# One more state in eleven leaves VectorE, and the experts' products follow the order in which their inputs come ready

## The chip, the cores and the metric

The kernel runs on one core of one Trainium2 chip. The metric is the time of one execution on the device in microseconds (us); lower is better.

## What is computed

The reference is one layer of a small network over 8 sequences of 257 rows with 256 channels, T = 2056 rows in all:

```python
h = _L0_tok_ref(...)                      # 256 rows per sequence from a state space kernel
h = concatenate([cls_tok, h], axis=1)     # 257 rows
h = h + _L0_attn_ref(_layernorm(h), ...)  # a Mamba block, 512 inner channels, 16 states
h = h + _L0_ffn_ref(_layernorm(h), w_g, c_fc, c_proj)   # 8 experts, top 2
```

The core of the Mamba block, for each sequence:

```python
def step(h, inp):
    dA_t, dBx_t, C_t = inp
    h = dA_t * h + dBx_t
    y_t = jnp.einsum('bdn,bn->bd', h, C_t)      # sum over the 16 states
    return (h, y_t)
```

The core of the experts (each takes at most CAP = 642 rows, in the kernel 6 tiles of 112 slots):

```python
h = jax.nn.gelu(jnp.einsum('ecd,edf->ecf', exp_batches, c_fc), approximate=False)
exp_out = jnp.einsum('ecf,efd->ecd', h, c_proj)
```

## The kernel before

Every engine's program is written out by hand; semaphores order the engines among each other, and an engine runs its own instructions in the order written. There are three blocks one after the other: the state space kernel, "mamba" and "experts". The change touches the last two.

**mamba.** A group is one sequence (8 groups), a step n is one of the 16 states (NS). All engines walk the steps alike (`steps`): in step n they do the work of state n of this group (`scan`), what is left of the group before (`finish`) and what prepares the next group (`project`). For state n:

- GpSimd multiplies the input by B (`bx_of`, L702), two instructions, two states ahead.
- TensorE transposes that into PSUM (`to_channels`, L1036, 8 transposes), one state ahead.
- ScalarE takes the exponential of the decay (`da_of`, L795, 4 instructions), one state ahead.
- VectorE runs the recurrence (`scan_of`, L925, 4 instructions of 128x256).
- TensorE transposes the states back to rows of time (`to_time`, L1052, 4 transposes for each half c of the rows) into bank 4 (c = 0) and bank 5 (c = 1). It does so in step n + 1, ahead of `to_channels` of n + 2.
- The sum over states, scaled by C, is formed there. Half c = 0 is always VectorE's (`add_of`, L940, in step n + 1, after that step's scan). Half c = 1 of the even states is VectorE's too; of the 8 odd states it is ScalarE's, which writes the scaled product to a buffer (`cy_of`, L814, in step n + 1 after the exponentials of that step), and GpSimd adds it up (`yp_of`, L710, in step n + 2). At the group's end GpSimd adds the two partial sums.

TensorE may not overwrite bank 5 before its last reader is done: `to_time` of n waits for `cy_ready` after an odd state and for `y1_added` after an even one.

The steps also hold the projections of the next group. In step 5 ScalarE loads another function table, evaluates SiLU four times (`xc`, L848, and `zs`, L851, in turn, each `zs` from a PSUM bank that TensorE fills at L1086) and loads the first table again; TensorE does the products for the second `zs` (L1086) and for `xd` (L1092) in its step 5, each only when the shared bank P_BANK has been read.

**experts.** VectorE routes the rows: it forms one-hot matrices (`rid`, `rw`, L1380), TensorE multiplies them (L1549), and VectorE gets the row numbers `idx` (L1404) and later the weights `wslot`. GpSimd gathers an expert's rows by indirect DMAs, three tiles to a half (`rows`, L1506). Products are made from two parts each (a high part and the rest): ScalarE writes the high part of the rows (`rows_high`, L1279), VectorE the low one (`rows_low`, L1421); of the weights GpSimd writes the high part (L1482) and VectorE the low one (`w1_low` L1427, `w2_low` L1432). `up` (L1577) forms 16 hidden units per expert (8 blocks f of channels, 2 halves h of the slots, 322 and 320 wide, f outermost), 6 matmuls each; ScalarE applies GELU twice (L1291 the high part, L1292 the whole), VectorE subtracts (`hidden_low`, L1442). `down` (L1588) then makes 6 tiles of output, 24 matmuls each, VectorE scales and accumulates them (`outputs`, L1453), and GpSimd scatters them (`put`). Expert e + 1's rows are transposed on TensorE (`rows_in`, L1563) between tiles of `down(e)`. `up(e)` begins when all rows of e are there in both parts; `down(e)` begins when all 16 units are there in both:

```python
pe.wait_ge(w2_split, 2 * (e + 1))
pe.wait_ge(h_split, 16 * (e + 1))
```

Of the kernel before, what the change touches and what calls it, by code (L numbers as in the profile page):

```python
# [23 lines left out]
P = 128  # L24
# [24 lines left out]
def vit_tower_kernel(nc, x, s4, cls, w_in, dpar, dtw_row, w_xp, w_out, ln_rows, w_g, c_fc, c_proj,  # L49
                     ident_in, tri_in, iota_in, tok_in, out):  # L50
    ctx = ExitStack()
    with ctx:
# [455 lines left out]
        with stage:  # L508
# [63 lines left out]
            NY1, NYP = NS // 2, NS // 2 - 1  # L572
# [104 lines left out]
            def _(pool):  # L677
# [27 lines left out]
                def yp_of(g, s, n):  # L705
                    if n % 2 and n > 1:
                        i = n // 2
                        pool.wait_ge(cy_ready, NY1 * g + i + 1)
                        wait(pool, yp_added, NYP * g + i - 1)
                        g_.tensor_tensor(yp[:, s, :], yp[:, s, :], cy[:, i % 2, :], ALU.add).then_inc(yp_added, 1)  # L710
# [73 lines left out]
            def _(act):  # L784
# [14 lines left out]
                def cy_of(g, s, n):  # L799
# [6 lines left out]
                    if n % 2:  # L806
                        i = n // 2
# [92 lines left out]
            def _(dve):  # L900
# [30 lines left out]
                def add_of(g, s, n):  # L931
                    it = g * NS + n
                    for c in range(CH):
                        if n == 0 or (c == 1 and n % 2):
                            continue
# [3 lines left out]
                        dve.wait_ge(done, it if c == 0 else NY1 * g + n // 2)  # L939
# [83 lines left out]
            def _(pe):  # L1023
# [16 lines left out]
                def to_time(g, s, n):  # L1040
                    it = g * NS + n
                    pe.wait_ge(scanned, 2 * (it + 1))
                    for c in range(CH):

                        if c == 0:
                            wait(pe, y0_added, it)
                        elif n % 2:
                            pe.wait_ge(y1_added, NY1 * g + n // 2 + 1)
                        else:
                            wait(pe, cy_ready, NY1 * g + n // 2)  # L1050
# [118 lines left out]
        with stage:  # L1169
# [48 lines left out]
            ht = sa("ht", [P, 4, CAP // 2 + 1])  # L1218
# [31 lines left out]

            @block.sync
            def _(sp):
# [9 lines left out]
                load(0)  # L1262
                with sp.Fori(1, NE) as e:
# [4 lines left out]
            def _(act):  # L1268
# [4 lines left out]
                def rows_high(e):  # L1273
                    for i in range(4):
# [6 lines left out]
                def gelu(e):  # L1281
                    for f in range(KF):
                        for h in range(2):
                            i = 2 * f + h
                            act.wait_ge(up_ready, 16 * e + i + 1)
                            wait(act, h_split, 16 * e + i - 3)
                            if i == 0:
                                apart(act)
                                wait(act, down_ready, SLOT_M * e)
                            n = HALVES[h].stop - HALVES[h].start  # L1290
                            a(hts[:, 0, f, HALVES[h]], bank[2 + i % 4][:, 0:n], ACT.Gelu).then_inc(h_high, 1)  # L1291
                            a(ht[:, i % 4, 0:n], bank[2 + i % 4][:, 0:n], ACT.Gelu).then_inc(gelu_done, 1)  # L1292
# [4 lines left out]
                rows_high(0)  # L1297
# [6 lines left out]
            def _(dve):  # L1304
# [84 lines left out]

                step(v.tensor_tensor(pw[:, :, :], pw[:, :, :], keep[:, :, :], ALU.mult))  # L1390
# [8 lines left out]

                dve.wait_ge(rid_done, 1)
                found = bank[2][:, 0:2 * NCOL].rearrange("p (e s m) -> p e s m", e=NE, s=2)
                step(v.tensor_scalar(far[:, :, :], found[:, :, 0, :], -64.0, float(NO_ROW), ALU.mult, ALU.add))
                v.tensor_tensor(idx[:, :, :], far[:, :, :], found[:, :, 1, :], ALU.subtract).then_inc(idx_ready, 1)  # L1404
# [29 lines left out]
                def hidden_low(e):  # L1434
                    for f in range(KF):
                        if f in (3, 5):
                            w2_low(e, f // 2 - 1)
                        for h in range(2):
                            i = 2 * f + h
                            dve.wait_ge(gelu_done, 16 * e + i + 1)  # L1440
                            n = HALVES[h].stop - HALVES[h].start
# [228 lines left out]
```

## Time and profile before

| what | value |
|---|---|
| time, median of 3 runs | 1089.93 us (1089.67 to 1091.38) |
| the profiled execution's own time | 1092.51 us, its span 1090.7 us |
| TensorE, VectorE busy over the span | 783.9 us, 847.0 us |
| ScalarE, GpSimd busy over the span | 492.9 us, 657.3 us |
| recurrence (L925) runs from / to | 157.4 / 735.1 us |
| first `up` / end of the last `down` | 812.3 / 1086.0 us |

The profile lists the busy time of each engine, groups of instructions by line and shape with the mean length of one and with the idle time just before them, and the chain of work that ended last. Instructions of one engine overlap a little (one ends after the next has begun), so that what an instruction costs a full engine is the distance of starts, which is read from the timeline. In the tables PE is TensorE, DVE is VectorE, ACT is ScalarE, POOL is GpSimd; PEclk is the granted clock of TensorE as a share of 2.4 GHz.

### The profile page before, as it was taken

How to read it: one execution, taken by the hardware profiler on the slowest of the kernel's cores; microseconds unless marked ns; L12 is line 12 of the kernel's file. 1: busy time of each engine (PE TensorE's matmuls, PEld its weight loads, DVE VectorE, ACT ScalarE, POOL GpSimd, SP SyncE). 2: the span in 40 equal slices, each digit the busy share in tenths (PEclk: the TensorE clock that was granted, in tenths of full speed). 3: DMA queues.
4: the chain of work that ended last, by engine and by line, in shares of the span. 5: the costliest groups of instructions: out<-in, count | busy, mean ns of one | idle time of the engine just before them, and what ended most of it. 6: DMA issues, size and time to landing. Idle time of an engine off the chain costs nothing. (4 is left out here: it accounts for less than half of the span.)

```text
span 1090.7 us, 18861 instructions
## 1 busy us (share of the span) xinstructions
PE 783.9 (72%) x5998; PEld 706.3 (65%) x5998; DVE 847.0 (78%) x1480; ACT 492.9 (45%) x1116; POOL 657.3 (60%) x710
## 2 busy tenths in 40 slices
PE   0554637778687697788787866663259999999997
PEld 0544426566676576667666755652149999999997
DVE  7995239999999999999999999892855565465652
ACT  2101247655656565566656666440014443244431
POOL 4862145665766848658657667643163767677673
PEclk9995669898898897987988989896559999999999
DMA  4001100000001001001010010000223332432310
GB/s 135 11 31 44 37 0 29 1 1 30 20 2 49 2 10 38 1 20 29 4 47 4 1 40 1 11 11 10 87 84 108 85 119 86 129 117 92 118 46 24
DMA packets 36563, 46.68 MB, mean 43 GB/s; under 512 B 14118, under 2 KB 27324, under 8 KB 36226
## 3 DMA queue, kind: packets, MB, share of 16 engines
q1 hardware_dynamic: 29570, 33.07, 9.4%
q0 software_dynamic: 6912, 12.66, 3.9%
q8 instruction: 36, 0.59, 0.2%
q14 instruction: 45, 0.37, 0.1%
HBM read 33.57 MB, written 11.81 MB: 42 GB/s over the span
## 5 line engine op out<-in xcount | busy, mean ns | idle before, releaser
L925 DVE TENSOR_TENSOR_SCAN hs<-da,h,bank 128x256 f32<-128x256 f32 x512 | 339.0, 721 | 10.9 <-PE bank L1036 8.9
L1052 PE MATMUL bank<-ident,hs 128*128 128x128 f32 x1024 | 164.5, 308 | 119.5 <-DVE yt L940 115.4
L1052 PEld LDWEIGHTS bank<-ident,hs 128*128 128x128 f32 x1024 | 131.0, 158 | 150.9 <-DVE hs L925 126.8
L795 ACT ACTIVATE da<-dt,neg_a 128x256 f32<-128x256 f32 x512 | 215.0, 504 | 1.1 <-issue 1.0
L702 POOL TENSOR_SCALAR bx<-dtxt,bc 128x512 f32<-128x512 f32 x256 | 186.1, 745 | 14.4 <-ACT dtxt L880 11.3
L1036 PE MATMUL bank<-ident,bx 128*128 128x128 f32 x1024 | 161.0, 310 | 5.6 <-POOL bx L702 5.6
L1588 PE MATMUL bank<-w2s,hts 128*112 128x256 f32 x1152 | 140.0, 281 | 12.0 <-DVE hts L1442 10.6
L1036 PEld LDWEIGHTS bank<-ident,bx 128*128 128x128 f32 x1024 | 142.2, 164 | 7.7 <-issue 4.2
L1588 PEld LDWEIGHTS bank<-w2s,hts 128*112 128x112 f32 x1152 | 135.4, 175 | 14.0 <-issue 14.0
L940 DVE SCALAR_TENSOR_TENSOR yt<-bank,bc,yt 128x512 f32<-128x512 f32 x176 | 123.4, 726 | 2.0 <-PE bank L1052 2.0
L1577 PE MATMUL bank<-xes,w1s 128*128 128x322 f32 (+1 forms) x768 | 118.0, 315 | 1.2 <-DVE xes L1421 1.2
L1577 PEld LDWEIGHTS bank<-xes,w1s 128*128 128x128 f32 x768 | 116.8, 193 | 1.5 <-issue 1.5
L814 ACT ACTIVATE cy<-bank,bc 128x512 f32<-128x512 f32 x56 | 38.5, 687 | 136.9 <-PE bank L1052 136.6
L1442 DVE TENSOR_TENSOR hts<-ht,hts 128x322 fp32r<-128x322 f32 (+1 forms) x128 | 75.5, 621 | 31.6 <-ACT ht L1292 31.1
L710 POOL TENSOR_TENSOR yp<-yp,cy 128x512 f32<-128x512 f32 x56 | 71.5, 1277 | 46.4 <-ACT cy L814 46.4
L1453 DVE SCALAR_TENSOR_TENSOR eo<-bank,wslot,acc 112x256 f32<-112x256 f32 x48 | 23.1, 482 | 93.5 <-PE bank L1588 90.1
L1519 POOL DMA_INDIRECT out<-eo,idx x48 | 50.8, 1057 | 66.0 <-DVE eo L1453 56.4
L1291 ACT ACTIVATE hts<-bank 128x322 fp32r<-128x322 f32 (+1 forms) x128 | 56.4, 440 | 62.1 <-PE bank L1577 47.5
L1506 POOL DMA_INDIRECT xr<-xt_scr,idx x48 | 50.8, 1057 | 34.2 <-issue 33.6
L1086 PE MATMUL bank<-xnt,win 128*128 128x256 f32 x256 | 67.1, 409 | 3.1 <-ACT xin L841 1.8
L1513 POOL DMA_INDIRECT acc<-out,idx x48 | 60.0, 1249 | 13.5 <-issue 13.5
L1279 ACT ACTIVATE xes<-bank 128x336 fp32r<-128x336 f32 x32 | 12.9, 450 | 120.6 <-PE bank L1563 120.4
(230 smaller groups left out, 1193.4 us busy)
## 6 DMA issues: line engine op xcount, KB each, us to landing
w<-in_c_fc SPq DMA_DIRECT2D x8, 1024.0 KB, 5.2
w<-in_c_proj SPq DMA_DIRECT2D x8, 1024.0 KB, 6.0
k_scr<-k_sb SPq DMA_DIRECT2D x8, 256.0 KB, 2.1
k_in<-k_scr SPq DMA_DIRECT2D x64, 32.0 KB, 2.2
x_res<-xn SPq DMA_DIRECT2D x8, 256.0 KB, 2.3
k_res<-k_in SPq DMA_DIRECT2D x8, 256.0 KB, 2.3
out<-h SPq DMA_DIRECT2D x8, 256.0 KB, 2.3
xt_scr<-xt SPq DMA_DIRECT2D x8, 256.0 KB, 2.3
```

The costliest lines, as they stand in the source:

```text
L702: g_.tensor_scalar(bx[:, n % 4, c, :], dtxt[:, s, c, :], bc[:, s, c, n + 1:n + 2], 1.0, ALU.mult, ALU.mult).then_inc(bx_ready, 1)
L710: g_.tensor_tensor(yp[:, s, :], yp[:, s, :], cy[:, i % 2, :], ALU.add).then_inc(yp_added, 1)
L795: ins = a(da[:, n % 4, k, :], dt[:, s, k, :], ACT.Exp, scale=neg_a[:, k, n:n + 1])
L925: ins = v.tensor_tensor_scan(hs[:, n % 2, k, :], da[:, n % 4, k, :], bank[2 * (n % 2) + k // 2][:, (k % 2) * GT:(k % 2 + 1) * GT], h0[:, k ...
L940: v.scalar_tensor_tensor(yt[:, s, c, :], bank[4 + c][:, :], scale, yt[:, s, c, :], ALU.mult, ALU.add)\
L1036: last = nc.tensor.transpose(b[:, i * GT + c * P:i * GT + (c + 1) * P], bx[:, n % 4, c, k * P:(k + 1) * P], ident[:, :])
L1052: last = nc.tensor.transpose(bank[4 + c][:, k * P:(k + 1) * P], hs[:, n % 2, k, c * P:(c + 1) * P], ident[:, :])
L1086: last = mm(P_BANK[:, i * GT:(i + 1) * GT], win[:, j, cols], xnt[:, j, :], start=(j == 0), stop=(j == KL - 1))
L1442: v.tensor_tensor(hts[:, 1, f, HALVES[h]], ht[:, i % 4, 0:n], hts[:, 0, f, HALVES[h]], ALU.subtract)\
L1513: g.indirect_dma_start(acc[:, m, :], None, out_rows, at(e, m), bounds_check=T - 1, oob_is_err=False).then_inc(acc_in, 16)
L1577: last = mm(bank[2 + i % 4][:, 0:n], w1s[:, w, j, f * P:(f + 1) * P], xes[:, x, j, HALVES[h]], start=(step == 0), stop=(step == len(produc ...
L1588: product = mm(bank[6 + m % 2][0:SLOT_P, 0:L], hts[:, x, f, m * SLOT_P:(m + 1) * SLOT_P], w2s[:, w, f, :], start=(step == 0), stop=(step = ...
```

## The change

**In mamba**, half c = 1 goes the way over ScalarE and GpSimd for 11 states, named in `APART`, instead of the 8 odd ones: the states 4, 8 and 12 are added. VectorE does the other four. Waits are counted anew.

**In experts**: the halves of the slots are 336 and 306 wide instead of 322 and 320, so that the first half is just the first three tiles. Expert 0 starts `up` with the rows of the first half alone, makes its 8 units of the first half first, and takes in the second half's rows after 5 units (`SECOND_ROWS`). `down` waits in parts: for 15 high parts at its start, for 15 low parts before its last 8 matmuls of tile 0, for all low parts at tile 3; its products with the hidden units' low part come last (`DOWN_PARTS`). VectorE computes `idx` ahead of the preparation of the weights instead of behind it. The queue of SP holds the loads of expert 1 until expert 0's rows are there.

```diff
+            APART = (1, 3, 4, 5, 7, 8, 9, 11, 12, 13, 15)
...
-                    if n % 2:
-                        i = n // 2
+                    if n in APART:
+                        i = APART.index(n)
                         act.wait_ge(ht_ready, 2 * (g * NS + n) + 2)
...
-                        if n == 0 or (c == 1 and n % 2):
+                        if n == 0 or (c == 1 and n in APART):
                             continue
...
-            HALVES = [slice(0, CAP // 2 + CAP // 2 % 2), slice(CAP // 2 + CAP // 2 % 2, CAP)]
+            HALVES = [slice(0, PITCH // 2), slice(PITCH // 2, CAP)]
 
             PARTS = [(0, 0), (0, 1), (1, 0)]
+            DOWN_PARTS = [(0, 0), (1, 0), (0, 1)]
...
+            def hidden_units(e):
+
+                if isinstance(e, int) and e == 0:
+                    return [(f, h) for h in range(2) for f in range(KF)]
+                return [(f, h) for f in range(KF) for h in range(2)]
+            SECOND_ROWS = 5
...
                 load(0)
+                sp.wait_ge(rows1, 48)
                 with sp.Fori(1, NE) as e:
...
                 def up(e):
+                    first = isinstance(e, int) and e == 0
                     pe.wait_ge(w1_split, KL * (e + 1))
-                    pe.wait_ge(x_split, 4 * (e + 1))
...
+                    pe.wait_ge(x_split, 4 * e + (2 if first else 4))
+                    for i, (f, h) in enumerate(hidden_units(e)):
+                        if first and i == SECOND_ROWS:
+                            rows_in(0, (2, 3))
+                        if first and i == KF:
+                            pe.wait_ge(x_split, 4)
...
                 def down(e, last=False):
                     pe.wait_ge(w2_split, 2 * (e + 1))
-                    pe.wait_ge(h_split, 16 * (e + 1))
+                    pe.wait_ge(h_high, 16 * e + 15)
                     for m in range(SLOT_M):
                         wait(pe, eo_taken, SLOT_M * e + m - 1)
-                        products = [(f, w, x) for w, x in PARTS for f in range(KF)]
+                        if m == SLOT_M // 2:
+                            pe.wait_ge(h_split, 16 * (e + 1))
+                        products = [(f, w, x) for w, x in DOWN_PARTS for f in range(KF)]
                         for step, (f, w, x) in enumerate(products):
+                            if m == 0 and step == 2 * KF:
+                                pe.wait_ge(h_split, 16 * e + 15)
```

ScalarE around step 5 of a group. In each list `da` x4 are the exponentials of one step, `cy` the scaled copy of bank 5, `xin` the copy ahead of the convolution. Before:

```order
L795 ACTIVATE da<-dt,neg_a 128x256 x8
L814 ACTIVATE cy<-bank,bc 128x512
L841 ACTIVATE xin<-bank 128x2x256
L795 ACTIVATE da<-dt,neg_a 128x256 x4
L65 ACT_TABLE_LOAD
L848 ACTIVATE xc<-cv 128x512
L851 ACTIVATE zs<-bank 128x512
L848 ACTIVATE xc<-cv 128x512
L851 ACTIVATE zs<-bank 128x512
L65 ACT_TABLE_LOAD
L795 ACTIVATE da<-dt,neg_a 128x256 x4
L814 ACTIVATE cy<-bank,bc 128x512
```

ScalarE at the same place in the changed kernel:

```order
L801 ACTIVATE da<-dt,neg_a 128x256 x8
L820 ACTIVATE cy<-bank,bc 128x512
L847 ACTIVATE xin<-bank 128x2x256
L801 ACTIVATE da<-dt,neg_a 128x256 x4
L820 ACTIVATE cy<-bank,bc 128x512
L65 ACT_TABLE_LOAD
L854 ACTIVATE xc<-cv 128x512
L857 ACTIVATE zs<-bank 128x512
L854 ACTIVATE xc<-cv 128x512
L857 ACTIVATE zs<-bank 128x512
L65 ACT_TABLE_LOAD
L801 ACTIVATE da<-dt,neg_a 128x256 x4
```

The copy of state 4 now stands between the exponentials of step 5 and the table load; the same happens in steps 9 and 13, without a table load there.

VectorE in the routing, from the last `rid` to the first `rw`, before:

```order
L1380 TENSOR_TENSOR rid<-oh,tval 128x768
L1390 TENSOR_TENSOR pw<-pw,keep 128x34
L1392 CAST wpb<-pw 128x34
L1393 TENSOR_TENSOR wrest<-pw,wpb 128x34
L1394 CAST wpb<-wrest 128x34
L1395 TENSOR_TENSOR wpart<-wrest,wpb 128x34
L1396 CAST wpb<-wpart 128x34
L1397 TENSOR_TENSOR wval<-wpb,oht 128x612
L1403 TENSOR_SCALAR far<-bank 128x48
L1404 TENSOR_TENSOR idx<-far,bank 128x48
L1380 TENSOR_TENSOR rw<-oh,wval 128x1296 x2
```

VectorE at the same place in the changed kernel:

```order
L1397 TENSOR_TENSOR rid<-oh,tval 128x768
L1409 TENSOR_SCALAR far<-bank 128x48
L1410 TENSOR_TENSOR idx<-far,bank 128x48
L1412 TENSOR_TENSOR pw<-pw,keep 128x34
L1414 CAST wpb<-pw 128x34
L1415 TENSOR_TENSOR wrest<-pw,wpb 128x34
L1416 CAST wpb<-wrest 128x34
L1417 TENSOR_TENSOR wpart<-wrest,wpb 128x34
L1418 CAST wpb<-wpart 128x34
L1419 TENSOR_TENSOR wval<-wpb,oht 128x612
L1397 TENSOR_TENSOR rw<-oh,wval 128x1296 x2
```

`far` and `idx` went ahead of the seven instructions that prepare the weights.

TensorE from the last product of the routing to the first units of expert 0, before:

```order
L1549 MATMUL bank<-rw,ohp 128x144 x34
L1563 MATMUL bank<-ident,xr 128x112 x12
L1577 MATMUL bank<-xes,w1s 128x322 x6
L1577 MATMUL bank<-xes,w1s 128x320 x6
L1577 MATMUL bank<-xes,w1s 128x322 x6
```

TensorE at the same place in the changed kernel, up to `down(0)`:

```order
L1565 MATMUL bank<-rw,ohp 128x144 x34
L1579 MATMUL bank<-ident,xr 128x112 x6
L1596 MATMUL bank<-xes,w1s 128x336 x30
L1579 MATMUL bank<-ident,xr 128x112 x6
L1596 MATMUL bank<-xes,w1s 128x336 x18
L1596 MATMUL bank<-xes,w1s 128x306 x48
L1611 MATMUL bank<-w2s,hts 112x256 x48
```

The second half's 6 transposes went behind the first 30 matmuls of `up(0)`.

## Rows read from the trace of the kernel before

**Rows 1.** Stages: us, busy of PE, PEld, DVE, ACT, POOL, PEclk, DMA (mamba).

```profile
161.00:734.00 573.00, 429.83 (x2708) 371.64 (x2706) 556.82 (x937) 346.76 (x754) 375.36 (x429) 0.88 0.05 17
```

**Rows 2.** Page, costliest groups: out<-in, shapes, xcount, busy us, mean ns, idle before.

```profile
L940 DVE SCALAR_TENSOR_TENSOR yt<-bank,bc,yt 128x512 f32<-128x512 f32 x176 | 123.4, 726 | 2.0 <-PE bank L1052 2.0
...
L814 ACT ACTIVATE cy<-bank,bc 128x512 f32<-128x512 f32 x56 | 38.5, 687 | 136.9 <-PE bank L1052 136.6
L710 POOL TENSOR_TENSOR yp<-yp,cy 128x512 f32<-128x512 f32 x56 | 71.5, 1277 | 46.4 <-ACT cy L814 46.4
```

**Rows 3.** Timeline of VectorE, steps 13 and 14: start, us, instruction.

```profile
361.93 2.64 DVE L925 TENSOR_TENSOR_SCAN hs<-da,h,bank 128x256 f32<-128x256 f32 x4
364.50 1.38 DVE L940 SCALAR_TENSOR_TENSOR yt<-bank,bc,yt 128x512 f32<-128x512 f32 x2
365.80 2.65 DVE L925 TENSOR_TENSOR_SCAN hs<-da,h,bank 128x256 f32<-128x256 f32 x4
...
369.01 2.64 DVE L925 TENSOR_TENSOR_SCAN hs<-da,h,bank 128x256 f32<-128x256 f32 x4
```

**Rows 4.** Timeline of the same group around step 5, all engines.

```profile
319.97 1.28 ACT L65 ACT_TABLE_LOAD   x1
...
322.96 1.04 PE L1052 MATMUL bank<-ident,hs 128*128 128x128 f32 x8
...
324.71 1.89 PE L1086 MATMUL bank<-xnt,win 128*128 128x256 f32 x8
...
325.54 0.63 ACT L848 ACTIVATE xc<-cv 128x512 f32<-128x512 f32 x1 [1.78 <-DVE cv L967]
...
327.37 1.91 PE L1092 MATMUL bank<-xc,wxp 128*33 128x256 f32 x8 [0.76 <-ACT zs L851]
...
328.55 1.71 ACT L795 ACTIVATE da<-dt,neg_a 128x256 f32<-128x256 f32 x4
...
336.25 2.65 DVE L925 TENSOR_TENSOR_SCAN hs<-da,h,bank 128x256 f32<-128x256 f32 x4
```

**Rows 5.** A stretch at the lower clock, columns as in rows 1.

```profile
356.00:360.00 4.00, 3.30 (x16) 2.93 (x15) 4.00 (x7) 0.00 (x0) 4.00 (x4) 0.50 0.00 0
```

**Rows 6.** Timeline of TensorE in that stretch: `to_time`.

```profile
358.28 1.94 PE L1052 MATMUL bank<-ident,hs 128*128 128x128 f32 x8 [0.70 <-DVE yt L940]
```

**Rows 7.** The chain that ended last, in order of time (start, us), expert 3's turn.

```profile
916.89 14.37 PE bank L1577 x96
932.71 5.86 PE bank L1588 x48
```

**Rows 8.** Timeline of ScalarE at the end of the same `up`.

```profile
930.39 0.44 ACT L1291 ACTIVATE hts<-bank 128x322 fp32r<-128x322 f32 x1
```

**Rows 9.** The same chain at the start of the experts.

```profile
804.42 5.19 DMA xr<-xt_scr,idx
...
812.28 16.39 PE bank L1577 x96
...
830.48 5.83 PE bank L1588 x48
```

**Rows 10.** Timeline of all engines from the routing to the start of the experts.

```profile
792.04 0.18 DVE L1390 TENSOR_TENSOR pw<-pw,keep 128x34 f32<-128x34 f32 x1
...
792.18 0.82 PE L1549 MATMUL bank<-rid,ohp 128*128 128x96 bf16 x8 [1.18 <-DVE rid L1380]
...
794.50 0.20 DVE L1404 TENSOR_TENSOR idx<-far,bank 128x48 uint32<-128x48 f32 x1
...
802.03 2.36 DVE L1427 TENSOR_TENSOR w1s<-w,w1s 128x1024 fp32r<-128x1024 f32 x2
...
805.43 2.08 POOL L1482 TENSOR_SCALAR w2s<-w 128x1024 fp32r<-128x1024 f32 x2
```

**Rows 11.** The recurrence's line by itself: duration ns min/median/max.

```profile
L925 DVE TENSOR_TENSOR_SCAN hs<-da,h,bank x512: 708/719/749, 157.4 to 734.4; 128x256 f32<-128x256 f32 x171
```

**Rows 12.** `hidden_low` by itself from 917 to 926 us, same columns.

```profile
L1442 DVE TENSOR_TENSOR hts<-ht,hts x9: 480/484/2834, 918.9 to 925.8; 128x322 fp32r<-128x322 f32 x5, 128x320 fp32r<-128x320 f32 x4
```

More of the change, by code:

```diff
@@ L571, in vit_tower_kernel, with added_before @@
                 pe=dict(xnt=1, inproj=(2, 3, 4, 5), xd=5, dtv=(6, 7), bc=9, dtxt=(12, 13), ygt=(1, 1), out=4, xtt=9, logit=10))
-            NY1, NYP = NS // 2, NS // 2 - 1
+            APART = (1, 3, 4, 5, 7, 8, 9, 11, 12, 13, 15)
+            NAP = len(APART)
+            NY1, NYP = NS - NAP, NAP - 1
+            def added_before(n):
+                return sum(m not in APART for m in range(n))
             block = stage.enter_context(nc.Block("mamba"))
@@ L1271, in _, with rows_high @@
                 a(ee[:, :], ee[:, :], ACT.Exp).then_inc(ee_ready, 1)
[L1273 to L1274 removed]
+                def rows_high(e, turns=range(4)):
+                    for i in turns:
                         act.wait_ge(tr_ready, 4 * e + i + 1)
@@ L1281, in gelu @@
                 def gelu(e):
[L1282 to L1292, printed above, removed]
+                    for i, (f, h) in enumerate(hidden_units(e)):
+                        if isinstance(e, int) and e == 0 and i == SECOND_ROWS:
+                            rows_high(0, (2, 3))
+                        act.wait_ge(up_ready, 16 * e + i + 1)
+                        wait(act, h_split, 16 * e + i - 3)
+                        if i == 0:
+                            apart(act)
+                            wait(act, down_ready, SLOT_M * e)
+                        n = HALVES[h].stop - HALVES[h].start
+                        a(hts[:, 0, f, HALVES[h]], bank[2 + i % 4][:, 0:n], ACT.Gelu).then_inc(h_high, 1)
+                        a(ht[:, i % 4, 0:n], bank[2 + i % 4][:, 0:n], ACT.Gelu).then_inc(gelu_done, 1)
                     if not (isinstance(e, int) and e == NE - 1):
@@ L1567, in up @@
                 def up(e):
+                    first = isinstance(e, int) and e == 0
                     pe.wait_ge(w1_split, KL * (e + 1))
-                    pe.wait_ge(x_split, 4 * (e + 1))
-                    for f in range(KF):
-                        for h in range(2):
-                            i = 2 * f + h
-                            wait(pe, gelu_done, 16 * e + i - 3)
-                            n = HALVES[h].stop - HALVES[h].start
-                            products = [(j, w, x) for w, x in PARTS for j in range(KL)]
-                            for step, (j, w, x) in enumerate(products):
-                                last = mm(bank[2 + i % 4][:, 0:n], w1s[:, w, j, f * P:(f + 1) * P], xes[:, x, j, HALVES[h]],
-                                          start=(step == 0), stop=(step == len(products) - 1))
-                            last.then_inc(up_ready, 1)
+                    pe.wait_ge(x_split, 4 * e + (2 if first else 4))
@@ new lines, in up @@
+                    for i, (f, h) in enumerate(hidden_units(e)):
+                        if first and i == SECOND_ROWS:
+                            rows_in(0, (2, 3))
+                        if first and i == KF:
+                            pe.wait_ge(x_split, 4)
+                        wait(pe, gelu_done, 16 * e + i - 3)
+                        n = HALVES[h].stop - HALVES[h].start
+                        products = [(j, w, x) for w, x in PARTS for j in range(KL)]
+                        for step, (j, w, x) in enumerate(products):
+                            last = mm(bank[2 + i % 4][:, 0:n], w1s[:, w, j, f * P:(f + 1) * P], xes[:, x, j, HALVES[h]],
+                                      start=(step == 0), stop=(step == len(products) - 1))
+                        last.then_inc(up_ready, 1)
```

50 lines of the change are left out of this document (26 added, 24 removed).

## The prediction

> **What bounds the kernel now.** I read the busy times by stage first, then the costliest groups, then the timeline of one group of sequences, and for the experts the chain of waits. In mamba VectorE is busy 556.8 of 573 us, TensorE 429.8, ScalarE 346.8, GpSimd 375.4 [rows 1]: VectorE is full, and what leaves it shortens the stage as long as nobody else comes late. In the experts the chain runs on TensorE without a break, but for a gap of 1.45 us between `up` and `down` (916.89 + 14.37 = 931.26, `down` starts at 932.71) [rows 7]. Ahead of the first `up` it runs over the gather of the second half's rows, which took 5.19 us from 804.42, and `up(0)` starts at 812.28 [rows 9]. So there are three places with three different limits.
>
> **Mamba: what is removed.** Three additions of 128x512 (states 4, 8, 12) leave VectorE in each of 8 groups, 24 of its 176. Their mean is 726 ns [rows 2], but starts overlap, so I take the distance of starts: step 13 with two additions lasts 365.80 - 361.93 = 3.87 us, step 14 with one 369.01 - 365.80 = 3.21 us [rows 3]. One addition is worth 0.66 by this pair, and 365.80 - 364.50 = 1.30 for two gives 0.65. **24 x 0.65 = 15.6 us**.
>
> **Mamba: what is added.** ScalarE gets 24 copies of 687 ns (16.5 us), GpSimd 24 additions of 1277 ns (30.6 us) [rows 2]. ScalarE comes to 363 us and GpSimd to 406 us of a stage of 557: neither becomes the bound by its sum. What matters is order, since each blocks on its own queue.
>
> Step 5 is the tight place. ScalarE now holds the copy of state 4 between the exponentials and the table load that used to start at 319.97; `to_time` of state 4 ends only at 322.96 + 1.04 = 324.00 [rows 4]. Behind the waiting copy stand the table load, four SiLUs, the second load and the exponentials of step 7. New times: copy 324.05 to 324.65, table load (1.28) to 325.95, `xc` (0.63) and `zs` (0.6, like it) to 327.2. Before, the second `xc` started at 325.54, so ScalarE is now some 2 us late. TensorE's second `zs` product, which ran at 324.71, waits for that copy: 327.2 to 329.1 (1.89 us). `zs` 329.15 to 329.75, then `xd` (1.91) to 331.7, `to_time` (1.04) to 332.75, `to_channels` of state 7 (1.04) to 333.8. Needed by VectorE's step 7, which started at 336.25 and, an addition lighter, will ask at 335.6 [rows 4]: 1.8 us to spare. The exponentials of step 7, at 328.55 before, come after the second table load at 331.1 and end at 332.8, 2.8 us early. So the block costs nothing at the higher clock, because VectorE's own step 5 is long (conv, residual, statistics).
>
> Steps 9 and 13 put a copy of about 0.6 us ahead of other ScalarE work. In step 13 the first bank 5 transposes of the next state can start after VectorE's first addition and must wait for the copy instead of for VectorE's second addition, which takes as long. I find no one who comes late: step 13 becomes 3.21 us like step 14, which runs without idle time of VectorE today [rows 3]. TensorE's need in a step is 2 x 1.04 at the higher clock.
>
> At the lower clock that changes. The granted clock is 0.50 (1.2 GHz) in 356 to 360 [rows 5], and there eight transposes take 1.94 us [rows 6], so two sets take 3.9 us, more than a step of 3.21. VectorE had no idle time in that stretch (4.00 of 4.00) [rows 5] since its steps 11 and 12 are not both short. TensorE had waited before that stretch (the 0.70 us in rows 6 is one of its waits); in the new step 5 it waits from 324.9 to 327.2. If 1.2 GHz holds through step 5 to 7, the four pieces above (1.89, 1.91, 1.04, 1.04) take 5.9 us more, less 1.8 to spare: 4.1 us a group. If it holds for half of them, 3.0 - 1.8 = 1.2 us. Bounds: 0 to 4.1 a group; I take 0, since the stage's mean grant is 0.88 [rows 1] and these pieces are back to back work.
>
> GpSimd's additions fall into steps 6, 10 and 14. There it waits for others today (46.4 us ahead of `yp` alone) [rows 2]. Could they slow VectorE? The 512 recurrences lasted 708 to 749 ns [rows 11] although GpSimd was busy two thirds of the stage, so at most 0.04 us each: nothing.
>
> The Trainium skill (Perfetto Trace Analysis, Optimizing Scalar/DVE Operations) says that GpSimd and VectorE share a read port, so that moving work between those two might not help. Taken at its hardest, each of the 24 additions would hold VectorE for its own length. Another page of the Trainium skill (SBUF — State Buffer, Who interferes with whom) limits this to VectorE instructions with two inputs in SBUF or in a two-port mode; the recurrence reads only one from SBUF, and its narrow spread agrees.
>
> **Experts: the gap between `up` and `down`.** `down` will ask for 15 high parts instead of all low ones. The 15th was written at 930.39 + 0.44 = 930.83, ahead of the end of `up` at 931.26 [rows 7, 8]. Its low part is an instruction of about 0.48 us (median) behind a second GELU as long as the first (0.44), so by about 931.8, and is asked for after 16 of 24 matmuls (16 x 5.86 / 48 = 1.95 us, 933.2). The last low part is asked for at tile 3, 9 us on. So the gap goes: 1.45 us in each of experts 1 to 7, **10.1 us**. Next in line is TensorE itself. The 336 and 306 columns sum to the same 642. GpSimd's period is shorter than TensorE's even then, and its transfers move with the outputs; I cost them at nothing.
>
> **Experts: the start.** `idx` was written at 794.50; seven instructions from 792.04 stood ahead of it [rows 10]. The product that it needs ends at 793.0, so `idx` comes at about 793.4, 1.1 us earlier, and what stood ahead is 1.1 us later: `w1_low(0)` at 803.1 to 805.5 instead of 802.03 to 804.4. The gathers go out 1.1 us earlier, and the first half's three land by about 801.6. The loads of expert 1 no longer run beside the second half's, which took 5.19 us for the last tile [rows 9]. That tile is no longer waited for ahead of `up(0)`. What is late next is VectorE: `w1_low(0)`, then the low part of the first half's rows (2 x 0.45), so `up(0)` at **806.4**, 5.9 us earlier.
>
> Against it: GpSimd's high part of `w2` (2.08 us, at 805.43 behind the last gather) [rows 10] moves to 804.3 and so beside `w1_low(0)`. In the trace an instruction of VectorE of this kind (both inputs in SBUF) that normally takes 0.48 took 2.83 us at 918.9, 2.35 more [rows 12], when the same GpSimd pair ran. So `up(0)` may come at 808.5. The Trainium skill (SBUF — State Buffer, Who interferes with whom) states the lock for such a pair; the trace agrees. Between 806.4 and 808.5 I take the middle, 807.5.
>
> `up(0)` itself: 16.39 us [rows 9], plus six transposes that now lie inside it (0.8 us). Against the 14.37 us of a later expert [rows 7] the first lost 2.0 us to the lower clock, and I let it lose them again. It ends at 807.5 + 17.2 = 824.7, and `down(0)` follows without its gap, against 830.48: **5.8 us** (bounds 4.8 to 6.9).
>
> **The sum.** -15.6 - 10.1 - 5.8 = **-31.5 us**. The profiled execution took 1092.5 us, so it would take 1061.0; it stands 2.6 us above the median of 1089.93, so the median comes to **1058.4 us**.
>
> **Rivals.**
> (a) TensorE's clock eats part of mamba's gain: 1.2 us in each of 7 groups, 8.4 us back, 1066.8. For it: the new waits in step 5 and the lower clock of rows 5. Against it: 1.8 us to spare.
> (b) The gap stays or only moves into tile 0 of `down` (the low parts are later than I read): 10.1 us back, 1068.5. Against it: 1.5 us between writing and asking. That the start does not move either (the change does not do what it says) belongs here: 5.8 more, 1074.
> (c) GpSimd's additions hold VectorE: at the hardest 24 x 1.277 = 30.6 us back, 1089.0, no change. Against it: rows 11.
> (d) **Slower**: in mamba 1.2 GHz holds from step 5 to 7 in each group (4.1 us x 7 = 28.7) and again in steps 12 to 14, where three steps of 3.21 meet two transposing sets of 1.94 each: 3 x 0.67 = 2.0 us x 7 = 14. That gives 1058.4 + 42.7 = 1101. It decides for slower once a group loses over 31.5 / 7 = 4.5 us. Against it: TensorE is busy 75% of the stage and the mean grant is 0.88.
>
> **How the numbers follow.** Forecast (1055 to 1062) 0.72; (a), 1062 to 1070, 0.13; (b) 0.06; (c) in full 0.03; (d) 0.03; faster than 1055, 0.03. The range from 1053 to 1070 holds the forecast, its bounds (start 4.8 to 6.9, clock up to 1.6 a group) and (a) and most of (b). A measurement of this kernel can tell about 0.2% from no change. Faster by over 0.2%: 0.94, within 0.2%: 0.03, slower 0.03.
>
> **What would show it.** Right: VectorE at over 97% of a mamba stage some 15 us shorter, with about 152 additions by VectorE and 80 copies to `cy`; no new idle time of VectorE ahead of the recurrence; the first matmul of `down` directly behind the last of `up` in the chain; `up(0)` starting 4 to 6 us earlier against the last recurrence. Wrong: new idle time of VectorE that ends with L1036 or L1052 at steps 6, 7 or 13 to 15 and more time at a clock of 0.50 would show (a) or (d); recurrences of over 0.8 us would show (c); a wait inside tile 0 of `down`, (b).

## The result and the profile after

Side by side on one chip the kernel before took 1090.66 us (median; 1089.67 to 1091.44) and the changed kernel **1065.4 us** (1061.68 to 1066.48): a ratio of 0.9767, 95% interval 0.9752 to 0.9782, or 25 us faster. The profiled execution took 1066.48 us, its span 1064.7 us. The forecast was 31.5 us.

First most of the mamba stage, columns as in [rows 1]; the stretch ends 5 us ahead of the last recurrence, so its length is not the stage's.

```profile
161.00:723.00 562.00, 415.25 (x2677) 353.03 (x2675) 547.44 (x902) 359.26 (x776) 401.80 (x451) 0.91 0.05 17
```

VectorE is still full (547.4 of 562 us), and the clock of TensorE is not lower but higher, 0.91 instead of 0.88. ScalarE and GpSimd are near the sums that the prediction gave them (363 and 406). But the stage is not 15 us shorter: the first recurrence starts at 156.6 and the last at 728.4 us, 571.8 us apart, where it was 577.0 [rows 11]. **Mamba gained 5.2 us, not 15.6.**

The page's costliest groups of the kernel after (line, engine, out<-in, count, busy us, mean ns, idle before):

```profile
L931 DVE TENSOR_TENSOR_SCAN hs<-da,h,bank 128x256 f32<-128x256 f32 x512 | 339.4, 724 | 10.6 <-PE bank L1042 8.9
...
L716 POOL TENSOR_TENSOR yp<-yp,cy 128x512 f32<-128x512 f32 x80 | 102.2, 1278 | 31.1 <-ACT cy L820 30.9
...
L820 ACT ACTIVATE cy<-bank,bc 128x512 f32<-128x512 f32 x80 | 54.8, 685 | 118.1 <-PE bank L1060 118.1
L946 DVE SCALAR_TENSOR_TENSOR yt<-bank,bc,yt 128x512 f32<-128x512 f32 x152 | 107.9, 727 | 0.3 <-PE bank L1060 0.3
...
L1094 PE MATMUL bank<-xnt,win 128*128 128x256 f32 x256 | 72.1, 432 | 19.5 <-ACT zs L857 17.0
```

The change did what it says: 152 additions instead of 176 [rows 2] and 15.5 us less of them on VectorE. The recurrence is as it was (724 ns, no new idle time). TensorE has a new wait of 17 us, for `zs` at L1094, but VectorE waits for nobody on its account. So VectorE is full, does 15.5 us less of one thing, and is only 5.2 us earlier: something else on VectorE has become longer. It stands among the smaller groups. Groups of VectorE from 150 to 730 us, of before:

```profile
L967 DVE SCALAR_TENSOR_TENSOR cv<-xin,par,cv 128x256 f32<-128x256 f32 x84 | 50.1, 636 | 1.0
L915 DVE TENSOR_SCALAR xt<-h,mv,rstd 128x256 f32<-128x256 f32 x14 | 7.8, 600 | 0.0
```

and of after:

```profile
L973 DVE SCALAR_TENSOR_TENSOR cv<-xin,par,cv 128x256 f32<-128x256 f32 x84 | 57.1, 720 | 1.0
L921 DVE TENSOR_SCALAR xt<-h,mv,rstd 128x256 f32<-128x256 f32 x14 | 13.1, 976 | 0.0
```

The same instructions on the same shapes: the convolution `cv` takes 7.0 us more and the normalised output `xt` 5.3 us more. -15.5 - 1.7 (idle time before the additions, 2.0 to 0.3) + 7.0 + 5.3 = -4.9 us, which is the 5.2 but for 0.3: these four account for the shortfall. Where it happens is in the timeline. One group of the kernel after, VectorE and GpSimd (start, us, instruction):

```profile
317.28 1.26 POOL L716 TENSOR_TENSOR yp<-yp,cy 128x512 f32<-128x512 f32 x1
...
317.80 5.01 DVE L973 SCALAR_TENSOR_TENSOR cv<-xin,par,cv 128x256 f32<-128x256 f32 x6
318.53 1.69 POOL L708 TENSOR_SCALAR bx<-dtxt,bc 128x512 f32<-128x512 f32 x2
...
321.21 1.31 POOL L716 TENSOR_TENSOR yp<-yp,cy 128x512 f32<-128x512 f32 x1 [0.99 <-ACT cy L820]
...
323.53 3.27 PE L1094 MATMUL bank<-xnt,win 128*128 128x256 f32 x8 [2.33 <-ACT zs L857]
...
332.89 2.65 DVE L931 TENSOR_TENSOR_SCAN hs<-da,h,bank 128x256 f32<-128x256 f32 x4
...
341.12 2.18 DVE L921 TENSOR_SCALAR xt<-h,mv,rstd 128x256 f32<-128x256 f32 x2
...
341.85 1.31 POOL L716 TENSOR_TENSOR yp<-yp,cy 128x512 f32<-128x512 f32 x1
```

and of the kernel before:

```profile
320.97 1.28 POOL L710 TENSOR_TENSOR yp<-yp,cy 128x512 f32<-128x512 f32 x1
...
321.48 4.03 DVE L967 SCALAR_TENSOR_TENSOR cv<-xin,par,cv 128x256 f32<-128x256 f32 x6
...
344.47 1.11 DVE L915 TENSOR_SCALAR xt<-h,mv,rstd 128x256 f32<-128x256 f32 x2
...
345.40 1.31 POOL L710 TENSOR_TENSOR yp<-yp,cy 128x512 f32<-128x512 f32 x1
```

Six instructions of the convolution take 4.03 us when the end of one GpSimd addition lies beside their start (320.97) and 5.01 when a second addition lies inside them; the new one (321.21) is that of state 4. In another group of the kernel after the addition of state 4 lies inside them by itself, and in another group of the kernel before none does (one line of each):

```profile
245.05 4.17 DVE L973 SCALAR_TENSOR_TENSOR cv<-xin,par,cv 128x256 f32<-128x256 f32 x6
247.23 1.32 POOL L716 TENSOR_TENSOR yp<-yp,cy 128x512 f32<-128x512 f32 x1 [0.98 <-ACT cy L820]
```

```profile
621.41 3.31 DVE L967 SCALAR_TENSOR_TENSOR cv<-xin,par,cv 128x256 f32<-128x256 f32 x6
```

Of the seven second halves of the convolution, five had an addition (state 3's) beside them before. After, state 4's is in all seven and state 3's beside six. The pair `xt` takes 2.18 us instead of 1.11 when the addition of state 7 starts inside it (341.85) instead of beside its end. Note where VectorE stands: the addition of state 4 belongs to GpSimd's step 6, but it ran while VectorE was still between its recurrences of states 4 and 5. And state 7's addition is none of the three that moved. It meets `xt` in five of the seven groups; what shifted it is not shown.

In the experts, the chain that ended last, in order of time, of the kernel after (it answers to [rows 7] and [rows 9]):

```profile
797.35 3.20 DVE w1s L1443 x2
800.54 0.84 DVE xes L1437 x2
801.39 0.14 issue
801.52 6.59 PE bank L1596 x30
808.11 0.58 PE bank L1579 x6
808.69 9.49 PE bank L1596 x66
818.18 5.61 PE bank L1611 x48
...
900.43 14.12 PE bank L1596 x96
914.55 5.63 PE bank L1611 x48
```

The gather has left the chain; the gap between `up` and `down` is gone (900.43 + 14.12 = 914.55); `up(0)` starts 73.1 us after the last recurrence's start, where it was 77.9. From `up(0)` to the end of the last `down` there were 812.28 to 1085.99 = 273.7 us and are now 801.52 to 1060.00 = 258.5: **15.2 us less**. The whole: 0.8 (the first recurrence is that much earlier; over all the runs below it starts at 154.7 to 157.2, so this is no effect of the change) + 5.2 + 4.8 + 15.2 = 26.0 us, the difference of the two profiled executions (1092.5 - 1066.5).

### The profile page after: what moved, and what is told of

It is laid out like the page before. It is cut to its first block and busy times, and to the rows that moved or that the text cites. A ratio compares the mean times of both kernels' runs of the same rounds, so it can differ in the third digit from the quotient of the medians.

```text
span 1064.7 us, 18935 instructions
## 1 busy us (share of the span) xinstructions
PE 766.9 (72%) x5998; PEld 687.3 (65%) x5998; DVE 849.0 (80%) x1456; ACT 506.1 (48%) x1140; POOL 685.5 (64%) x734
## 5 line engine op out<-in xcount | busy, mean ns | idle before, releaser
L931 DVE TENSOR_TENSOR_SCAN hs<-da,h,bank 128x256 f32<-128x256 f32 x512 | 339.4, 724 | 10.6 <-PE bank L1042 8.9
L1042 PE MATMUL bank<-ident,bx 128*128 128x128 f32 x1024 | 150.9, 297 | 3.3 <-POOL bx L708 3.2
L1042 PEld LDWEIGHTS bank<-ident,bx 128*128 128x128 f32 x1024 | 132.5, 156 | 6.1 <-POOL bx L708 3.4
L716 POOL TENSOR_TENSOR yp<-yp,cy 128x512 f32<-128x512 f32 x80 | 102.2, 1278 | 31.1 <-ACT cy L820 30.9
L1596 PE MATMUL bank<-xes,w1s 128*128 128x306 f32 (+1 forms) x768 | 116.3, 312 | 4.4 <-DVE xes L1437 4.4
L820 ACT ACTIVATE cy<-bank,bc 128x512 f32<-128x512 f32 x80 | 54.8, 685 | 118.1 <-PE bank L1060 118.1
L946 DVE SCALAR_TENSOR_TENSOR yt<-bank,bc,yt 128x512 f32<-128x512 f32 x152 | 107.9, 727 | 0.3 <-PE bank L1060 0.3
L1458 DVE TENSOR_TENSOR hts<-ht,hts 128x336 fp32r<-128x336 f32 (+1 forms) x128 | 77.2, 634 | 29.1 <-ACT ht L1309 28.3
L1308 ACT ACTIVATE hts<-bank 128x336 fp32r<-128x336 f32 (+1 forms) x128 | 56.3, 440 | 63.9 <-PE bank L1596 56.9
L1094 PE MATMUL bank<-xnt,win 128*128 128x256 f32 x256 | 72.1, 432 | 19.5 <-ACT zs L857 17.0
L1535 POOL DMA_INDIRECT out<-eo,idx x48 | 50.6, 1055 | 52.0 <-DVE eo L1469 45.5
L1094 PEld LDWEIGHTS bank<-xnt,win 128*128 128x128 f32 x256 | 52.6, 214 | 31.1 <-ACT zs L857 19.1
L973 DVE SCALAR_TENSOR_TENSOR cv<-xin,par,cv 128x256 f32<-128x256 f32 x96 | 62.4, 690 | 10.2 <-POOL cv L742 9.0
```

Of the source, the lines that this page charges most:

```text
L931: ins = v.tensor_tensor_scan(hs[:, n % 2, k, :], da[:, n % 4, k, :], bank[2 * (n % 2) + k // 2][:, (k % 2) * GT:(k % 2 + 1) * GT], h0[:, k ...
L946: v.scalar_tensor_tensor(yt[:, s, c, :], bank[4 + c][:, :], scale, yt[:, s, c, :], ALU.mult, ALU.add)\
L973: ins = v.scalar_tensor_tensor(cv[:, k, :], xin[:, k, 1 + tap:1 + tap + GT], conv_w[:, k, tap:tap + 1], cv[:, k, :], ALU.mult, ALU.add)
L1042: last = nc.tensor.transpose(b[:, i * GT + c * P:i * GT + (c + 1) * P], bx[:, n % 4, c, k * P:(k + 1) * P], ident[:, :])
L1094: last = mm(P_BANK[:, i * GT:(i + 1) * GT], win[:, j, cols], xnt[:, j, :], start=(j == 0), stop=(j == KL - 1))
L1458: v.tensor_tensor(hts[:, 1, f, HALVES[h]], ht[:, i % 4, 0:n], hts[:, 0, f, HALVES[h]], ALU.subtract)\
```

## The experiments

Which ones pay is a question of what meets what, so a wait on GpSimd, which has slack, brings the time back. **Q**: VectorE is late because what ScalarE and TensorE give it has become later (the longer step 5), and the longer instructions are a side effect. For the experts: what the start pays, and where the unforeseen 4 us come from. Each ratio is against the kernel before on the same chip.

**Each half of the change alone.** First mamba's with the experts of before, then the experts' with mamba of before.

> Mamba's part of the change alone, the experts as before. Theory P (the new GpSimd additions hold two kinds of VectorE instructions at the shared port): the stage saves 24 x 0.65 = 15.6 us and gives back about 7 us in the convolution (L973, 84 instructions from 636 to about 720 ns) and 5 us in the last normalisation (14 instructions from 600 to about 976 ns), so 5 us in all: about 1085.5 against 1090.7. Rival W (the missing gain is lost in the experts' half of the change or where the two meet): the stage saves 15 us here, about 1075.

Measured: ratio 0.9949 (0.9932 to 0.9965), 5.6 us faster; convolution 55.7 us, `xt` 13.1 us. The loss shows without the experts' part.

> The experts' part of the change alone, mamba as before. The traces of before and after put 4.8 us to the start and 15.2 us to the time from the first up to the last down: about 1070.7 by theory P. Rival W: 1090.7 - 10 = 1080 if the experts' part gave back what mamba saved.

Measured: ratio 0.9841 (0.9811 to 0.9872), 17.3 us faster; convolution 48.7 us, `xt` 7.8. I had expected 20 us: in its profile `up(0)` starts 74.3 us after the last recurrence's start, 1.2 later than in the change, for `w1_low(0)` took 4.55 us and not 3.20 (more on this below). The two halves sum to 22.9 us against 25.4 for both; their intervals (1.8 and 3.3 us either way) cover the difference. The shortfall shows in mamba alone, its recurrences 572.7 us apart; an interplay of two or three microseconds could not be seen here.

**GpSimd waits for the convolution.** State 4's addition only after the convolution's second half is done (diffs here are against the changed kernel):

```diff
+                        if n == 4 and not (isinstance(g, int) and g == GROUPS - 1):
+                            pool.wait_ge(conv_ready, 2 * (g + 2))
                         pool.wait_ge(cy_ready, NAP * g + i + 1)
```

> The changed kernel with one wait more: GpSimd's addition of state 4 waits until VectorE's convolution of the next group is over. Theory P: the convolution goes back from 720 to about 636 ns, 7 us of 84 instructions, about 1058.4. Rival Q (VectorE's instructions are longer for another reason, and what GpSimd does later is late for others): no change or slower, 1065 to 1068.

Measured: 1059.72 us, ratio 0.9697 (0.9657 to 0.9737). The recurrences are 564.5 us apart (571.8). The convolution fell to 47.8 us, below the kernel before, for state 3's addition too had shifted out of it in four of seven groups (in two before); `xt` fell to 9.9, though nothing was done for it. The added wait stands on GpSimd for 14.5 us in all. Of the 12.5 us that leave the two groups, 7.3 arrive: the gaps between VectorE's instructions, from the first to the last recurrence, grew by 4.1 us, 1.9 of it ahead of additions and 1.7 ahead of recurrences. VectorE now waits for others a little.

**And state 7's addition for `xt`:**

```diff
+                        if n == 7:
+                            wait(pool, xt_ready, CH * g)
```

> As e3_conv_wait, and GpSimd's addition of state 7 waits until VectorE has normalised the group before (xt). Theory P: these 14 instructions go back from 976 to about 600 ns, 5 us more: about 1053. Rival Q: the wait holds back the instructions behind it on GpSimd (1 + u, the fix of relu), which VectorE's dt waits for; 1058 to 1062.

Measured: 1057.11 us, ratio 0.9663 (0.9631 to 0.9696); `xt` 8.0 us, recurrences 561.3 us apart. Timeline of this kernel, the same place of the group:

```profile
314.32 3.30 DVE L977 SCALAR_TENSOR_TENSOR cv<-xin,par,cv 128x256 f32<-128x256 f32 x6
...
317.79 1.26 POOL L720 TENSOR_TENSOR yp<-yp,cy 128x512 f32<-128x512 f32 x1 [2.27 <-DVE cv L977]
...
335.93 1.22 DVE L925 TENSOR_SCALAR xt<-h,mv,rstd 128x256 f32<-128x256 f32 x2
337.39 1.27 POOL L720 TENSOR_TENSOR yp<-yp,cy 128x512 f32<-128x512 f32 x1 [0.70 <-DVE xt L925]
```

3.30 instead of 5.01, and 1.22 instead of 2.18. The time is not told apart from the run before (I had expected 5 us more); the recurrences are 3.2 us closer. Nothing on ScalarE or TensorE was changed; only GpSimd was made later. That is P and speaks against Q.

**The wait for `xt` alone** separates the two prices:

> The changed kernel with the wait for the normalisation of the group before (xt) ahead of GpSimd's addition of state 7, and no wait for the convolution. Theory P: the 14 instructions of xt go back from 976 to about 600 ns, 5 us of their 13; the convolution stays at 720: ratio about 0.972. If the length of xt came from something else than that addition, 0.977.

Measured: 1063.14 us against 1094.61, ratio 0.9711 (0.9676 to 0.9746); `xt` 8.2 us, convolution 55.7. `xt` comes down by itself and leaves the convolution nearly as it was (57.1). By recurrences, which are 568.6 us apart, it is worth 3.2 us.

**The wait already ahead of state 3's addition** (`n == 3` in the place of `n == 4`, with the wait for `xt`):

> As e4_conv_xt_wait, but the wait for the convolution stands ahead of GpSimd's addition of state 3, so that this addition and the B products behind it (bx) stay out of the convolution too. Theory P: the convolution falls to about 580 ns (3.48 us for six, as in the half that meets no GpSimd addition), 2 to 4 us less than e4: ratio 0.963 to before. Rival Q: bx is late for the transposes of state 8, and VectorE shows idle time ahead of L931 that ends with L1042: no gain over e4 (0.966).

Measured: 1054.92 us against 1092.12, ratio 0.9657 (0.9609 to 0.9705); convolution 41.8 us, 8 us below the kernel before; recurrences 558.4 us apart, though the time is not told apart from the run with the wait at state 4. Its timeline:

```profile
313.00 1.35 POOL L708 TENSOR_SCALAR bx<-dtxt,bc 128x512 f32<-128x512 f32 x2
...
315.89 2.70 DVE L977 SCALAR_TENSOR_TENSOR cv<-xin,par,cv 128x256 f32<-128x256 f32 x6
...
318.67 1.26 POOL L720 TENSOR_TENSOR yp<-yp,cy 128x512 f32<-128x512 f32 x1 [4.32 <-DVE cv L977]
```

With GpSimd idle the six instructions take 2.70 us. So the same six cost 2.70 with nobody beside them, 3.30 where only a pair of `bx` runs beside them, 4.03 with `bx` and the end of one addition, 4.17 with `bx` and one addition wholly inside, and 5.01 with `bx` and both. The kernel before had been paying this price too.

Not all of it arrives: against the change the convolution and `xt` take 20 us less, and the recurrences are 13.4 us closer. The gaps between VectorE's instructions grew by 5.6 us. The longest of them is 1.66 us, in one group at 474.74, where VectorE waits for `to_time` of TensorE at a granted clock of 0.55 (470 to 475).

**The moved additions narrowed to one column** (the sum is left incomplete):

```diff
-                        g_.tensor_tensor(yp[:, s, :], yp[:, s, :], cy[:, i % 2, :], ALU.add).then_inc(yp_added, 1)
+                        w = 1 if n in (4, 8, 12) else DI
+                        g_.tensor_tensor(yp[:, s, 0:w], yp[:, s, 0:w], cy[:, i % 2, 0:w], ALU.add).then_inc(yp_added, 1)
```

> The changed kernel, with GpSimd's additions of states 4, 8 and 12 cut to one column of 512: that part of the sum is left out. ScalarE's copies and all waits stay. Theory P: the convolution comes back to about 636 ns or less and xt to 600, so some 10 us less than the changed kernel: ratio about 0.967. If ScalarE's copies in steps 5, 9 and 13 or TensorE's lower clock cost mamba its gain (the rivals a and d of the prediction), no change: 0.977.

Measured: 1060.2 us, ratio 0.9706 (0.967 to 0.9742); the convolution fell by 7.9 us to 49.2 (4.01 us for the six instructions in the groups with state 3's addition, which is left whole, beside them), `xt` stayed at 13.2. The convolution is P's; what I expected of `xt` and of the time (10 us less, measured about 7) missed, for state 7's addition, which meets it, was still whole.

**A GpSimd instruction of the same length that only writes** in the place of the moved additions (one column is still added, the rest left out):

```diff
+                        if n in (4, 8, 12):
+                            g_.tensor_tensor(yp[:, s, 0:1], yp[:, s, 0:1], cy[:, i % 2, 0:1], ALU.add)
+                            g_.memset(blank_w[:, :], 0.0).then_inc(yp_added, 1)
```

> The changed kernel, with GpSimd's additions of states 4, 8 and 12 replaced by one column of the addition and a memset of a scratch tile about as long (1408 columns, some 1.3 us): that part of the sum is left out. GpSimd is as busy as in the changed kernel but reads almost nothing. Theory P in its narrow form (VectorE is held by GpSimd instructions that read SBUF while it takes two inputs from there): the convolution comes back to 620 to 640 ns as in e6. Rival P2 (any GpSimd instruction holds it): the convolution stays near 720 ns.

Measured: 1063.74 us against 1092.27, ratio 0.9734 (0.9694 to 0.9775), from two executions; convolution 47.7 us. Its timeline:

```profile
315.57 3.30 DVE L978 SCALAR_TENSOR_TENSOR cv<-xin,par,cv 128x256 f32<-128x256 f32 x6
317.75 0.25 POOL L718 TENSOR_TENSOR yp<-yp,cy 128x1 f32<-128x1 f32 x1 [0.98 <-ACT cy L825]
317.94 1.27 POOL L719 MEMSET blank_w<- 128x1408 f32 x1
```

The memset lasts as long as the addition did, and 0.93 of its 1.27 us lie inside the convolution (317.94 to 318.87). The convolution takes the 3.30 us that it takes with `bx` alone beside it, where an addition that starts 2.18 us in, as the one column does here, made it 4.17. It is reading by GpSimd that holds VectorE, not that GpSimd is busy; for `xt` this was not tried. The Trainium skill (SBUF — State Buffer, Who interferes with whom) says the same: a VectorE instruction with two inputs in SBUF is held by a GpSimd instruction that reads SBUF, and not by one that only writes. The trace agrees, 4.17 against 3.30 us.

**The widths of the halves back to 322 and 320**, all else as in the change:

```diff
-            HALVES = [slice(0, PITCH // 2), slice(PITCH // 2, CAP)]
+            HALVES = [slice(0, CAP // 2 + CAP // 2 % 2), slice(CAP // 2 + CAP // 2 % 2, CAP)]
...
-                        if m == SLOT_M // 2:
+                        if m == 2:
```

> The changed kernel with halves of 322 and 320 columns as before; the wait for all low parts then stands at tile 2. The order of the units and the parts stays. Theory H (the new widths made up shorter by 0.25 us): up takes 14.37 instead of 14.12 us, 8 x 0.25 = 2 us more than the changed kernel, 0.979. Rival: the matmuls take as long for the same sum of columns, and the shorter up comes from the gap that is gone; no change, 0.977.

Measured: 1066.08 us, ratio 0.9761 (0.9727 to 0.9795): the time does not tell it from the change (0.9767). The chain does. Of this kernel:

```profile
834.73 14.36 PE bank L1596 x96
849.09 5.58 PE bank L1611 x48
```

`up` takes 14.36 us, as before [rows 7], against 14.12 with 336 and 306; over 8 experts that is 1.9 us, and `up(0)` to the end lasted 260.5 us against 258.5. The means of the distance of starts are 149 and 150 ns for 322 and 320 columns, 154 and 140 ns for 336 and 306. But the first two tiles of `down` (x48) take 5.6 us with either widths, where the chain gave them 5.86. TensorE's timeline of the kernel after says what that is:

```profile
900.27 14.29 PE L1596 MATMUL bank<-xes,w1s 128*128 128x336 f32 x96
914.39 5.79 PE L1611 MATMUL bank<-w2s,hts 128*112 128x256 f32 x48
```

From first start to last end they take 5.79 us, where it was 5.86 [rows 7]: 0.07 less. The other 0.16 is the closed gap's: their first matmul now starts before the last one of `up` has ended (914.39, and 900.27 + 14.29 = 914.56), and the chain counts only what lies behind that end.

**The start.** With both waits of mamba kept, GpSimd's high part of `w2(0)` is held until the rows' first half is split:

```diff
+                    if e == 0:
+                        pool.wait_ge(x_split, 2)
```

> As e5_conv3_xt_wait, and GpSimd's high part of w2 for expert 0 waits until VectorE has made the low part of the first rows. Theory P at the experts' start: w1_low(0) falls from 3.20 us for the pair to 2.36, up(0) starts 0.8 us earlier, 0.8 us less than e5. Rival: the high part is then late for w2_low or the gathers behind it, and up(0) or down(0) waits: same or slower.

Measured: 1052.68 us, ratio 0.964 (0.9606 to 0.9673). `w1_low(0)` takes 2.36 us, where it took 3.20 in the change and 4.54 in the run with both waits and without this hold. The time is not told apart from that run's. The mamba part repeats: convolution 41.7, `xt` 8.2, recurrences 558.7 us apart.

Then, on top of that, `idx` moved back behind the preparation of the weights:

> As e8_waits_and_w2_late, with idx computed behind the preparation of the weights again. Theory S (the start of the experts is now set by VectorE's weights, not by the gathers, so that moving idx ahead costs the 0.92 us that VectorE waits for the product): from the start of the last rid to the first up 1 us less than in e8; 0.1% faster. Rival: the first half's rows, then 1.1 us later, become the last to come: the same or slower.

Measured: 1052.35 us, ratio **0.9625** (0.9601 to 0.9649), the fastest of all and not told apart from the run before it. Counted from the start of VectorE's last `rid`, `up(0)` starts 13.8 us after it instead of 15.2, but its first 30 matmuls take 7.37 us instead of 6.40 at a lower granted clock (0.62 instead of 0.73), and the first `down` comes 31.25 us after it instead of 31.70. Once the second half's rows are out of the chain, computing `idx` early brings nothing that these runs can measure. A kernel with state 14 moved as well has a deadlock in its waits and gave no time, so whether a twelfth state would pay is open.

**The hold of expert 1's loads** taken away from the changed kernel:

```diff
-                sp.wait_ge(rows1, 48)
```

> The changed kernel without the wait that holds expert 1's weights on SP's queue. The 1 MB load then runs beside the gathers of the second half. Theory S: these rows are needed only 6.6 us after up(0) begins, so up(0) starts and runs as in the changed kernel: 0.977. Rival: the transposes inside up(0) wait for them, and down(0) starts up to 2 us later.

Measured: 1067.06 us, ratio 0.9765 (0.9726 to 0.9804), from two executions: not told apart from the change. `up(0)` came 17.4 us after the start of the last `rid` (15.6 in the change), but not for the load: `w1_low(0)` met GpSimd's `w2` pair from its start. Timeline of this kernel:

```profile
798.22 4.54 DVE L1442 TENSOR_TENSOR w1s<-w,w1s 128x1024 fp32r<-128x1024 f32 x2
798.48 2.07 POOL L1497 TENSOR_SCALAR w2s<-w 128x1024 fp32r<-128x1024 f32 x2
```

The same 17.4 us stand in the profiles of the experts' half alone and of the run with both waits, which keep the hold. So the start of the experts has two lengths 1.8 us apart, and small shifts decide between them.

## Why the prediction was right and where it was wrong

The direction and the range held (1065.4 in 1053 to 1070); the forecast was 7 us too fast, outside the 1055 to 1062 that had 0.72. That the range held is in part luck: its upper part was there for the clock (rival (a), 1062 to 1070), which is not what happened, and of the 10.4 us missed in mamba 4.9 came back from elsewhere (0.8 + 0.5 + 3.6). By its own steps, with the measured terms from the profiled executions:

| term | forecast | measured |
|---|---|---|
| mamba | -15.6 | -5.2, and -0.8 ahead of it |
| gap `up` to `down` | -10.1 | -10.1 |
| start, until `down(0)` | -5.8 (4.8 to 6.9) | -6.3 |
| rest of the experts | 0 | -3.6 |
| sum | -31.5 | -26.0 |

- **What leaves VectorE** (24 x 0.65 = 15.6 us): right, 15.5 us of busy time.
- **The walk through step 5**: right in what it said of VectorE. TensorE's second `zs` product waits 2.33 us for ScalarE (and takes 3.27 us, not the 1.89 of the higher clock: the granted clock is 0.59 from 323.5 to 326.8), the recurrence of state 7 starts at 332.89 behind its addition, and VectorE's idle time before the recurrence is 10.6 us (10.9 before). Rivals (a) and (d) are out: the stage's clock was 0.91 and VectorE's idle time did not grow.
- **The step that failed** is "Could they slow VectorE? ... nothing". It looked at the recurrence alone. Its spread [rows 11] was right and its mean stayed (724 ns), and by the very rule that the prediction quoted, that says nothing of VectorE's other instructions. The convolution reads two operands from SBUF, `xt` is a `TENSOR_SCALAR`; together they took 12.3 us more. The row that shows it was in the trace of before: the convolution's second half took 4.03 us or more in five groups, with an addition of GpSimd beside it, and 3.31 in two without. So rival (c), given 0.03 in full, came in part, and not as priced: not 24 additions by their own length, but eight additions more beside seven convolutions (7.0 us, the clean case 4.17 - 3.31 = 0.9 us for one), and in five of seven groups `xt` met by an addition that was there before (1.07 us).
- **Placing by step numbers** failed with it. "Steps 6, 10 and 14" were read as if VectorE stood in the same step; the trace has GpSimd's step 6 addition at 321.21, ahead of VectorE's recurrence of state 5.
- **The gap**: right in place and, in the chain's count, in size (7 x 1.45 us), and rival (b) is out: the page counts no wait of TensorE inside `down`.
- **The start**: `up(0)` was put 73.1 us after the last recurrence's start and came at 73.1, by the mechanism named: GpSimd's `w2` beside `w1_low(0)` (798.06 for 3.38 us and 797.35 for 3.20 us). That it came out to the tenth is luck: the prediction took the middle between no price and 2.1 us, the pair cost 0.84 here, and 2.2 (4.54 us) in five of the runs whose experts' code at this place is the change's own or lacks only the hold. `down(0)` came 0.5 us earlier than forecast, for `up(0)` took 16.66 us with its six transposes and not 17.2.
- **Undersized**: the widths were costed at nothing and gave 0.25 us in each later `up`; the first two tiles of `down` gave 0.23 in the chain in each expert: 7 x 0.25 + 8 x 0.23 = 3.6 us. The first is shown by the run with 322 and 320. Of the second, 0.16 belongs to the gap, which was worth that much more than its idle time; for the remaining 0.07 it is shown only that it is not the widths.

## What to carry to other kernels

When work moves to GpSimd, list every VectorE instruction with two operands in SBUF or of the `TENSOR_SCALAR` kind that it can meet, by the times of the trace and not by step numbers, and compare two instances of the same instruction, one with and one without GpSimd beside it: that gives the price before anything is changed. An engine with slack can be made to wait until the full engine is past such an instruction; two waits on GpSimd shortened mamba by another 10.5 to 13.4 us, where the change itself had given 5.2. An instruction that was not touched (here the addition of state 7) can end up in a worse place too, so compare the mean length of every group of the full engine before and after: the loss showed there and not as idle time.

## What was not expected of the hardware

- Five prices for six equal convolution instructions: 2.70, 3.30, 4.03, 4.17 and 5.01 us, by what GpSimd reads beside them; a memset of which 0.93 us lie inside them costs nothing.
- Who is held turns on very little. The first of the two `xt` instructions takes 0.91 us beside a `bx` of 0.69 us in five groups of the kernel after, and 0.40 us beside a `bx` of 0.89 to 0.90 us in six of the seven groups of the kernel before. In the first case `bx` starts 0.06 to 0.07 us behind it, in the second 0.07 to 0.08, and one group of the kernel after, at 0.07, is of the second kind.
- The pair `w1_low(0)` takes 2.36, 3.20 or 4.54 us, by where GpSimd's `w2` pair falls (behind it, from 0.7 us after its start, or from 0.3 us after). In the 3.20 case GpSimd's pair was stretched as well, 3.38 us instead of 2.08.
- Two halves of 336 and 306 columns are cheaper in these matmuls than 322 and 320 (14.12 against 14.36 us for 96 matmuls, 642 columns a pair in both). Why is open.
- Closing the gap of 1.45 us between `up` and `down` brought 0.16 us more than TensorE's idle time in it, for a matmul starts that much before the last one ends when nothing stands between them.
